# A divided third chunk of a shared expert, and one of four weight subtractions on another engine

## The diff under test

The third shared chunk is divided: two of its units (AHEAD = 2) with their share of the down product stay in front of the works, and the other four run after the sixteenth work as a seventeenth (TAIL), whose weights, those of the shared expert, are loaded and split again. The results of these four are added to H by two further additions (TAIL_ADD) between the first and second mixture. Semaphore targets are counted in units. In every next routed work from the third on, VectorE does the fourth of the four subtractions, after its subtraction of the rows; GpSimd does the first three, and all four for the seventeenth. The prior's table (tau, tmu, tden), the shares and the mixing weights are computed on VectorE in front, before the first three additions, and not after the works. The diff, cut:

```diff
@@ constants @@
+TAIL = WORKS + 1
+TAIL_AT = ((6, 0), (6, 1), (7, 0))
+TAIL_ADD = ((6, 8, 6), (8, 9, 7))
+AHEAD = 2
@@ sync: loads @@
+                if n == TAIL:
+                    sp.dma_start(W0[n % 2]["stage"][:], moe0w[0]).then_inc(ld_stage[n % 2], 16)
+                    return
...
+            load_down(TAIL)
@@ counts, down products @@
+        def units(n):
+
+            return (n + 1) * FC0 + AHEAD
+
+        TAIL_U = units(TAIL) - AHEAD
+        TAIL_D = 9 + 2 * WORKS
...
-                for fc in range(FC0):
+                for fc in these:
                     last = nc.tensor.matmul(dst, A0["h"][qpar][:, fc, t * P:(t + 1) * P], W0[par]["down"][:, fc, :],
-                                            start=(fc == 0), stop=(fc == FC0 - 1))
+                                            start=(fc == these[0]), stop=(fc == these[-1]))
@@ subtractions @@
-        def e_split_low(engine, eng, n, par):
+        def e_split_low(engine, eng, n, par, parts=range(4)):
-            for i in range(4):
+            for i in parts:
...
             if rows is not None:
                 e_rows_low(dve, *rows)
+                e_split_low(nc.vector, dve, *rows, (3,))
@@ tensor @@
-            e_gate_up(pe, 2, 0, 0, 2)
+            e_gate_up(pe, 2 * FC0, 0, 0, 2, range(AHEAD))
             e_rows(pe, 1, 1, 32)
-            e_down(pe, 2, 0, 0, 0, True, 16)
+            e_down(pe, 2 * FC0, 0, 0, 0, True, 16, range(AHEAD))
...
             e_pe(WORKS, 0, None, 8 * WORKS)
-            e_down(pe, WORKS + 2, 0, WORKS, 0, False, 8 * WORKS + 16)
+            e_down(pe, units(WORKS), 0, WORKS, 0, False, 8 * WORKS + 16)
+            e_gate_up(pe, TAIL_U, TAIL, 1, 2, range(AHEAD, FC0))
+            e_down(pe, TAIL_U, 1, TAIL, 1, True, 8 * WORKS + 16, range(AHEAD, FC0))
@@ scalar @@
-            e_act(act, 2, CHW, None, None)
+            e_act(act, 2 * FC0, CHW, None, None, these=range(AHEAD))
             for i in range(4):
-                e_split_act(act, 2, 0, i, 48, 3)
+                e_split_act(act, 2, 0, i, 48, 2 * FC0 + AHEAD)
             e_rows_high(act, 1, 1, None)
...
-            e_act(act, WORKS + 2, WT, None, None)
+            e_act(act, units(WORKS), WT, (TAIL, 1, 8 * WORKS + 32, units(WORKS)), None)
+            e_act(act, TAIL_U, CHW, None, None, these=range(AHEAD, FC0))
@@ gpsimd @@
-                e_split_low(nc.gpsimd, pool, n, n % 2)
-                pool.wait_ge(S0["w_lo"], 4 * n + 4)
+                e_split_low(nc.gpsimd, pool, n, n % 2, range(3))
+                pool.wait_ge(S0["w_lo"], 4 * n + 3)
                 if n > 3:
                     send_home(n - 3)
-            for n in range(WORKS - 2, WORKS + 1):
-                send_home(n)
+            pool.wait_ge(S0["w_lo"], 4 * WORKS + 4)
+            send_home(WORKS - 2)
+            pool.wait_ge(st_y[0], 16 * (WORKS - 2))
+            e_split_low(nc.gpsimd, pool, TAIL, 1)
+            pool.wait_ge(S0["w_lo"], 4 * TAIL + 4)
+            send_home(WORKS - 1)
+            send_home(WORKS)
             for par in range(2):
                 pool.wait_ge(st_y[par], 16 * WORKS)
 
+            pool.wait_ge(S0["down_ready"], TAIL_D + 3)
@@ vector @@
             e_split_low(nc.vector, dve, 1, 1)
-            for i in range(3):
-                e_acc(dve, i)
-            e_dve(dve, 2, 0, CHW, 3, None, None)
+            prior()
             share(sc, E0, comb[:], True)
             weights()
+            for t0, t1, at in SHARED_ADD[0:3]:
+                e_acc(dve, t0, t1, at, t1)
+            e_dve(dve, 2 * FC0, 0, CHW, 3, None, None, these=range(AHEAD))
...
             e_copy(dve, WORKS, 0, 16 * WORKS - 32)
+            e_dve(dve, TAIL_U, 1, CHW, 2 * WORKS + 7, None, None, these=range(AHEAD, FC0))
...
             mixture(0)
             statistics(2, 0)
             normal(2, 0)
+            for t0, t1, at in TAIL_ADD:
+                e_acc(dve, t0, t1, at, TAIL_D + t1 - 6)
+            dve.wait_ge(S0["acc_done"], len(SHARED_ADD) + len(TAIL_ADD))
             mixture(1)
```

More of the change, by code:

```diff
@@ L367, in load_down @@
                     sp.wait_ge(S["down_ready"], 9 + 2 * (n - 2))
+                if n == TAIL:
+                    sp.dma_start(W0[n % 2]["down"].rearrange("p a b -> p (a b)"), moe0d[0]).then_inc(ld_w2[n % 2], 16)
+                    return
                 sp.dma_start(W0[n % 2]["down"].rearrange("p a b -> p (a b)"), moe0d[bass.ds(
@@ L387, in _ @@
                     load_rows(n)
-                if n < WORKS:
-                    load_weights(n + 1)
+                load_weights(n + 1)
                 load_down(n)
+            load_down(TAIL)
             for par in range(2):
@@ L611, in e_silu, with e_gate_up @@
             return bank[gate_bank(fc, True)][:, 0:width] if routed else A0["s"][fc % 2][:, 0:width]
-        def e_gate_up(pe, q, n, par, c, units=range(MOE0.fc)):
+        def e_gate_up(pe, u, n, par, c, these=range(MOE0.fc)):
             width = WT if c is None else CHW
-            if units[0] == 0:
+            if these[0] == 0 or n == TAIL:
                 if c is None:
@@ L619, in e_gate_up @@
                 pe.wait_ge(S0["w_lo"], n * 4 + 4)
-            for fc in units:
+            for fc in these:
                 if c is not None or (isinstance(n, int) and n == 1 and fc < 2):
-                    if not (isinstance(q, int) and q == 0 and fc < 2):
-                        pe.wait_ge(S0["silu_ready"], q * FC0 + (fc - 1))
+                    if not (isinstance(u, int) and u == 0 and fc < 2):
+                        pe.wait_ge(S0["silu_ready"], u + (fc - 1))
                 elif not (isinstance(n, int) and n == 1 and fc == 2):
-                    pe.wait_ge(S0["h_ready"], q * FC0 + (fc - 2))
-                if not (isinstance(q, int) and q == 0 and fc < 2):
-                    pe.wait_ge(S0["clip_ready"], q * FC0 + (fc - 1))
+                    pe.wait_ge(S0["h_ready"], u + (fc - 2))
+                if not (isinstance(u, int) and u == 0 and fc < 2):
+                    pe.wait_ge(S0["clip_ready"], u + (fc - 1))
                 for mat in range(2):
@@ L633, in e_gate_up, with e_down @@
                 last.then_inc(S0["gu_ready"], 1)
-        def e_down(pe, q, qpar, n, par, shared, loaded):
-            pe.wait_ge(S0["h_ready"], q * FC0 + FC0)
+        def e_down(pe, u, qpar, n, par, shared, loaded, these=range(MOE0.fc)):
+            pe.wait_ge(S0["h_ready"], u + these[-1] + 1)
             pe.wait_ge(ld_w2[par], loaded)
@@ L640, in e_down @@
                 if shared:
-                    at, side = SHARED_AT[3 * q + t]
+                    at, side = TAIL_AT[t] if n == TAIL else SHARED_AT[u // FC0 * 3 + t]
                     dst = bank[at][:, side * D:(side + 1) * D]
-                    if q == 2 and side == 0:
+                    if u == 2 * FC0 and side == 0:
                         pe.wait_ge(S0["acc_done"], at - 3)
@@ L670, in e_rows, with e_split_act @@
             last.then_inc(x_T, 1)
-        def e_split_act(act, n, par, i, staged, q):
+        def e_split_act(act, n, par, i, staged, used):
             if i == 0:
                 act.wait_ge(ld_stage[par], staged)
-                if q is not None:
-                    act.wait_ge(S0["gu_ready"], q * FC0)
+                if used is not None:
+                    act.wait_ge(S0["gu_ready"], used)
             mat, two = i // 2, i % 2
@@ L697, in e_split_low, with e_act @@
                 ins.then_inc(S0["w_lo"], 1)
-        def e_act(act, q, width, following, rows, between={}):
+        def e_act(act, u, width, following, rows, between={}, these=range(MOE0.fc)):
             routed = width == WT
[L702 to L705, removed]
+            for fc in these:
+                act.wait_ge(S0["gu_ready"], u + (fc + 1))
+                if not routed and not (isinstance(u, int) and u == 0 and fc < 2):
+                    act.wait_ge(S0["h_ready"], u + (fc - 1))
                 nc.scalar.activation(e_silu(fc, width, routed), bank[gate_bank(fc, routed)][:, 0:width],
@@ L720, in e_rows_high, with e_clip, e_product @@
             nc.scalar.activation(XWh[par][:], bank[6][:], ACT.Copy).then_inc(x_hi, 1)
[L722 to L726, removed]
+        def e_clip(dve, u, fc, width):
+            dve.wait_ge(S0["gu_ready"], u + (fc + 1))
+            if width == CHW and not (u == 0 and fc < 2):
+                dve.wait_ge(S0["h_ready"], u + (fc - 1))
             nc.vector.tensor_scalar(A0["t"][fc % 2][:, 0:width], bank[2 + fc % 2][:, 0:width], LIMIT, -LIMIT,
                                     ALU.min, ALU.max).then_inc(S0["clip_ready"], 1)
-        def e_product(dve, q, qpar, fc, width):
-            dve.wait_ge(S0["silu_ready"], q * FC0 + (fc + 1))
-            dve.wait_ge(S0["clip_ready"], q * FC0 + (fc + 1))
+        def e_product(dve, u, qpar, fc, width):
+            dve.wait_ge(S0["silu_ready"], u + (fc + 1))
+            dve.wait_ge(S0["clip_ready"], u + (fc + 1))
```

(94 more changed lines are left out.)

## What the kernel has to compute

```python
def _expert(xf, W1, W2, W3):
    gate = jnp.minimum(xf @ W1, LIMIT)
    up = jnp.clip(xf @ W3, -LIMIT, LIMIT)
    return jax.nn.silu(gate) * up @ W2
# D = 192, I = 768, E = 8 experts, K = 2 picks a token
_, indices = jax.lax.top_k(routed_scores, K)
...
y = _expert(flat, w1s, w2s, w3s)                     # shared expert, all tokens
...
routed = jnp.einsum('etd,te->td', out_e, combine)
return (y + routed).reshape(B, T, D)
```

## The kernel as it stood

| what | value |
|---|---|
| time, median of 3 (lowest to highest) | 630.59 us (624.52 to 630.67) |
| profiled execution, its own time | 625.8 us |
| profiled execution, span | 624.0 us |
| busy PE / DVE / ACT / POOL | 550.4 / 356.3 / 256.5 / 252.7 us |
| mean granted TensorE clock | 0.91 |

### One profiled run, no edit

The page is one execution under the profiler, slowest core; times in us unless marked ns, Lnnn a source line. Parts: engine busy times, 40 slices in busy tenths (PEclk is TensorE's granted clock), DMA queues, the critical chain, the costliest instruction groups (busy, mean ns, idle before and its releaser), DMA issues.

```text
span 624.0 us, 10125 instructions
## 1 busy us (share of the span) xinstructions
PE 550.4 (88%) x3648; PEld 527.6 (85%) x3648; DVE 356.3 (57%) x872; ACT 256.5 (41%) x526; POOL 252.7 (40%) x199
## 2 busy tenths in 40 slices
PE   5899888899999989999997378399799979999997
PEld 5888888699989989999896368398789878999997
DVE  0566766346645554455454766966875666345554
ACT  0367431243534544454342144455444335243432
POOL 1404006614767677777773013735753300011300
PEclk9899768899999999999999598578668789799999
DMA  8720005434456566566641330000020200000001
GB/s 351 277 116 3 0 1 202 164 123 157 157 170 211 179 202 252 194 205 227 219 120 39 112 140 0 2 1 2 0 71 1 69 1 1 1 2 1 1 1 57
DMA packets 22347, 62.88 MB, mean 101 GB/s; under 512 B 6400, under 2 KB 14976, under 8 KB 19616
## 3 DMA queue, kind: packets, MB, share of 16 engines
q1 hardware_dynamic: 19904, 57.39, 26.8%
q0 software_dynamic: 2400, 4.93, 2.2%
HBM read 53.34 MB, written 8.97 MB: 100 GB/s over the span
## 4 chain that ended last, share of the span: by engine, by line
PE 66%; DVE 12%; POOL 6%; DMA 6%; ACT 4%; issue 4%; POOLq 0%; SPq 0%; DVEq 0%; ACTq 0%
PE bank L632 17%; PE bank L432 9%; PE bank L652 9%; PE bank L452 6%; PE bank L1055 4%; DMA slots_out<-YO,XR 4%; POOL w0t L693 3%; PE bank L799 3%; PE bank L1069 3%; POOL w0l L695 3%; PE bank L1027 2%; PE bank L880 2%; PE bank L1043 2%; PE bank L820 2%; PE bank L785 2%
## 5 line engine op out<-in xcount | busy, mean ns | idle before, releaser
L695 POOL TENSOR_TENSOR w0l<-stage,w0h 128x768 fp32r<-128x768 f32 x32 | 58.7, 1835 | 79.8 <-ACT w0h L679 34.1
L652 PE MATMUL bank<-w0d,a0h 128*128 128x192 f32 x492 | 86.3, 331 | 3.5 <-issue 2.2
L652 PEld LDWEIGHTS bank<-w0d,a0h 128*128 128x128 f32 x492 | 80.9, 192 | 5.9 <-issue 4.7
L727 DVE TENSOR_SCALAR a0t<-bank 128x256 f32<-128x256 f32 (+1 forms) x114 | 50.8, 445 | 53.1 <-PE bank L632 49.4
L706 ACT ACTIVATE bank<-bank 128x256 f32<-128x256 f32 x96 | 35.3, 368 | 99.5 <-PE bank L632 94.8
L693 POOL TENSOR_TENSOR w0t<-stage,w0t 64x768 fp32r<-64x768 f32 x32 | 58.1, 1816 | 11.7 <-ACT w0t L679 7.1
L632 PE MATMUL bank<-XWh,w0h 128*128 128x256 f32 x192 | 55.6, 290 | 5.1 <-POOL w0t L693 3.6
L632 PE MATMUL bank<-XWh,w0t 128*128 128x256 f32 x192 | 54.3, 283 | 0.0
L632 PE MATMUL bank<-XWh,w0l 128*128 128x256 f32 x192 | 54.1, 282 | 0.0
L632 PE MATMUL bank<-XWl,w0t 128*128 128x256 f32 x192 | 54.0, 281 | 0.0
L632 PE MATMUL bank<-XWl,w0h 128*128 128x256 f32 x192 | 54.0, 281 | 0.0
(11 more groups left out here) (259 smaller groups left out, 1416.0 us busy)
## 6 DMA issues: line engine op xcount, KB each, us to landing
stage<-moe0w SPq DMA_DIRECT2D x17, 1536.0 KB
w0d<-moe0d SPq DMA_DIRECT2D x17, 576.0 KB
stage<-moe1w SPq DMA_DIRECT2D x4, 1056.0 KB, 4.9
marked_rows<-zero SPq DMA_DIRECT2D x4, 772.0 KB, 13.1
patch<-patches SPq DMA_DIRECT2D x4, 768.0 KB, 7.8
XR<-marked_rows SPq DMA_DIRECT2D x16, 192.0 KB, 2.4
G<-slots_out SPq DMA_DIRECT2D x6, 288.0 KB, 4.3
XR<-marked_rows SPq DMA_DIRECT2D x16, 65.0 KB, 2.4
```

Of the source, the lines that this page charges most:

```text
L652: last = nc.tensor.matmul(dst, A0["h"][qpar][:, fc, t * P:(t + 1) * P], W0[par]["down"][:, fc, :], start=(fc == 0), stop=(fc == FC0 - 1))
L695: ins = engine.tensor_tensor(W0[par]["l"][:, mat, :], src, W0[par]["h"][:, mat, :].bitcast(F32), ALU.subtract)
L727: nc.vector.tensor_scalar(A0["t"][fc % 2][:, 0:width], bank[2 + fc % 2][:, 0:width], LIMIT, -LIMIT, ALU.min, ALU.max).then_inc(S0["clip_re ...
```

## A guess before measuring

GpSimd was taken to bound the works, and TensorE once the fourth subtraction is gone. Gains of 9 + 7.5 - 1.3 - 0.9 + 1 = about 15 us gave 615 us, range 606 to 623 us.

## Measured

Change in run time: -2.6%.

| kernel | median | lowest to highest | executions |
|---|---|---|---|
| before | 629.21 us | 624.52 to 630.67 | 4 |
| after | 611.69 us | 610.66 to 613.01 | 4 |

The ratio of after to before is 0.9735, with a 95% interval from 0.9677 to 0.9794: 2.1 to 3.2% faster. The profiled execution of after took 612.08 us, its span is 608.8 us; that of before had a span of 624.0 us.

A forecast was written before the change was run, and what follows sets the result against it.

The forecast's parts named there:

- GpSimd's cycle: In the routed works: sending, transfer and four subtractions make 12.2 to 13.4 us a work; without the fourth, 10.3 to 11.5 us.
- The size of it: In the routed works: fourteen works at 11.7 instead of 12.4 us on average give 7.5 us.
- TensorE's own pace: In one routed work: TensorE's pieces 7.36 + 0.44 + 3.90 us make 11.7 us.
- The front, 9 us: Ahead of the works: four of six units leave, 11.1 us, of which 9 count; copies end about 1.5 us after TensorE is free.
- The four units behind the works: At the end: 7.0 + 4.1 us lie in TensorE's idle time; GpSimd's subtractions cost 1.3 us, two additions 0.9 us.
- The clock, 1 us: Behind the works: a clock that need not fall, 0.75 from 350 to 365 us, is worth about 1 us.
- The other side: VectorE's copies held up, mixture pushed back 11.1 us, slower clock in the following attention: near 638 us; slower by over 1%, 0.03.

## Looking back

### Why the prediction was right

The main cause: GpSimd set the pace of the routed works, and one of its four weight subtractions was taken from it. A work went from 12.36 to 11.47 us, at which TensorE has no idle time, and thirteen works from 160.69 to 149.12 us. With that subtraction alone moved to VectorE the kernel took 0.978 and 0.981 of the time before on two chips; with the chunk's division alone 0.992; with both 0.974 and 0.967. In the profiles the first is worth 12.1 us and the second 6.3 us from third chunk to first projection.

**Which engine bounds the works.** The prediction said GpSimd's cycle of two sends, a transfer and four subtractions, 12.2 to 13.4 us, and TensorE once one subtraction is gone. Right: with the subtraction put back the works took 161.6 us again, with transfer and subtractions in the chain of waits. In the Trainium skill, Perfetto Trace Analysis, "Optimizing Scalar/DVE Operations", it is said that moving operations between VectorE and GpSimd might not help, since they share a read port. Here it did. VectorE does in 0.95 us what took GpSimd 1.79 us, and it begins after GpSimd's third has ended (in one work at 234.96 us, against 232.47 + 1.82 us). In none of fourteen works do the two meet.

**The size of it.** Mis-sized, twice. The prediction put 7.5 us; its own figures, fourteen works at 0.7 us, make 9.8. And it took TensorE's own pace as 11.7 us from a work that TensorE began after a short idle time, with units of 7.36 us. Entered without idle time they take 7.12 us, so a work is 7.12 + 0.44 + 3.90 = 11.46 us. Thirteen works gained 11.6 us, 4.1 more than predicted.

**The total owes something to luck.** The predicted gain was about 15 us, and the span fell by 15.2 us, from 624.0 to 608.8. But the works' surplus of 4.1 us was cancelled by 4.0 us that were lost ahead of the third chunk, of which the prediction said nothing. The medians fell by 17.5 us, to 611.69 where 615 us was predicted; the executions of before alone spread over 6 us.

**The front, 9 us.** Right for the stretch that it meant: 9.7 us from third chunk to first work (17.94 to 8.22), with ScalarE's four weight copies and the row copy in the chain as said, for some 3.5 us. The 1.5 us that it allowed for them would take 11.1 us to 9.6, not to 9. What the prediction did not see is the stretch ahead of it. The down products of the first two chunks start between 105.6 and 108.1 us and the third chunk anywhere from 120.1 to 129.7 us, at 124.49 and 129.68 us in one and the same program. With the chunk divided this stretch took 18.8 to 22.7 us in six profiles, with the chunk whole 12.6 to 18.3 us in four. Whether the division lengthens it stays open. With the weight load of the second work issued later the third chunk still started at 129.19 us, and with the small operations moved forward and the chunk whole at 120.11 us, so neither of these does it.

**The four units behind the works.** The prediction said that they lie in time in which TensorE stands still and that the mixture is hardly held up. Right: without the seventeenth work the stretch from the sixteenth to the first projection is 30.8 us, with it 34.0 us, so 11.1 us of TensorE work cost 3.2 us. The prediction had 1.3 us for GpSimd's subtractions ahead of the last sends and 0.9 us for two additions. The last send came 0.8 us later, and the mixture another 0.6 us, because VectorE had still to end the last product of the four units. The additions took about 0.7 us. The rest, 1.1 us, is a collision that it missed: GpSimd's clearing of qkw (1.38 us) must now wait for the last down products and so falls on VectorE's three scalings, which took 2.10 us in place of 0.96; with the clearing held back they took 0.96 us again. By the Trainium skill, SBUF — State Buffer, "Who interferes with whom", a scaling (`tensor_scalar`) in a two-port mode and a GpSimd instruction exclude each other for a whole instruction. The trace agrees: the three scalings took 0.38, 1.52 and 0.36 us, so one of them is late by about a clearing, and they are not all slower by a share.

**The clock, 1 us.** About right against kernels without the four units. With them the granted clock behind the mixture was 0.83 and the twenty matmuls of the first projection took 5.26 and 5.31 us. With VectorE's subtraction and the chunk whole the clock there was 0.50, and they took 5.98 to 6.15 us in three profiles. Against the kernel before itself (5.14 us, granted 0.72) nothing was gained there, so the time of this projection also depends on what the clock did before. From this projection to the end the change took 268.5 and 268.7 us, those three kernels without the four units 270.5 to 271.5 us, and the kernel before 269.3 us.

**The other side.** The prediction allowed for 638 us, if VectorE's subtraction held up its copies and the four units pushed everything behind them back. It did not come about. VectorE was busy 96.87 of 149.12 us in the works, and its subtraction ended 1.6 us before the next work.

### What to carry to other kernels

Where two engines take turns at setting the pace, read the chain through one whole cycle, add up its pieces, and take the other engine's pace from a cycle in which it waits for nothing: the difference is the gain, and it is multiplied by the number of cycles. Work moved into another engine's idle time is nearly free, but look at what had been standing in that time: here a clearing that used to run unseen was pushed onto the critical chain. And compare variants on one chip, from landmark to landmark. Taken from different series of runs, the subtraction alone (609.84 us) looked as good as the whole change (611.69 us); beside each other on one chip they took 617.91 and 609.32 us.

### What the runs showed of the hardware

- In the down products between about 107 and 122 us TensorE was often released one matmul at a time, about 0.7 us or two or three times that apart, with no wait that the profile names. One kernel ran all 72 in 12.11 us and had its gaps in the units behind them; others needed up to 22 us. With 1.5 MB less to load in that stretch it was the same. GpSimd's scatter by indirect DMA ran in that stretch in every profile, until 119 to 122 us, and was never taken away. The cause is open.
- One program can differ from chip to chip by more than within one: the subtraction alone took 609.84 us (609.08 to 612.08) on one and 617.91 us (615.69 to 620.25) on another. The kernel before took 623.72 us (620.09 to 631.02) and 629.11 us (626.22 to 633.63), ranges that overlap.
- Three scalings of VectorE took 0.38, 1.52 and 0.36 us with a 1.38 us clearing by GpSimd beside the second, and 0.96 us together without it.
